# A decoder layer on one core: the expert weights are split inside the loop instead of in front of it, and delta is made ahead of half of the rank counts

## The chip, the cores and the metric

One core of a Trainium2 chip runs the whole kernel in one launch. The metric is device microseconds of that core, the median over the runs of a kernel. TensorE is called PE here, VectorE DVE, ScalarE ACT, GpSimd POOL; SP is the engine that issues most of the transfers. DMA queues named ACTq and SPq are filled by ACT and SP.

## The reference, cut to what matters

The layer works on x, 4 batches of 256 tokens of width 256 (1024 tokens in all), and has three parts.

```python
# sparse attention: only the tokens with the largest importance keep their keys and values
importance = (x @ Wi + bi)[..., 0]
mask = (importance > threshold) or among the 32 largest        # threshold: 52nd largest of a batch
q = x @ Wq + bq;  k = (x @ Wk + bk) * mask;  v = (x @ Wv + bv) * mask
x1 = layernorm(x + softmax(q k^T / 4) v @ Wo + bo)             # 16 heads of width 16
# a state-space scan over the second input, gated by x1
u     = silu(causal_conv(in_proj_w @ ctx))                     # 256 channels x 256 steps x 4 batches
delta = softplus(dt_proj_w @ dt_lo + dt_proj_b)                # dt_lo, B, C: x_proj_w @ u
state = state * exp(delta * A) + (delta * u) * B               # 16 states for each channel
y     = (sum over the states of state * C + D * u) * silu(x1)
x2 = layernorm(x1 + y)
# a mixture of 8 experts, the two best of each token
mixed = sum over 2 experts of gate_e * gelu(x2 @ expert_w[e] + expert_b[e])
out = layernorm(x2 + mixed @ out_w + out_b)
```

All is fp32. The 8 expert weights are 2 MB in all. For accuracy the expert products are made of a high part and a low part: high is the weight rounded to the matmul's short format, low is the weight minus high. `ew_hi` and `ew_lo` hold them, 128 partitions x 4096 values each.

## The kernel before, in words

Each engine has its own instruction stream, written out by hand, and the streams meet at semaphores (`wait_ge`). Within a stream the order is fixed: an instruction whose semaphore is not there yet holds everything behind it on its engine. There are three stages.

**The preamble.** SP and ACT issue all loads at once. PE makes the convolution's input, the importances and the queries; DVE makes the convolution and u; then two strands cross on DVE. One is the **rank counts**: `count(t)` for the 8 tiles of 128 tokens compares every token with all of its batch (two L918 instructions and one L920 each, with an accumulated sum); from the counts come the ranks and `onehot` (L963 to L969), the matrix that selects 52 tokens of each batch. PE multiplies x by `onehot` (L430, L434), ACT copies the result, PE makes the keys and values of the selected tokens (L444, L458). The other strand is **delta**: PE's `delta_proj`, DVE's `clamped` (L945), ACT's Exp and Ln (L724, L730), DVE's `delta` (L973) and `du` = delta x u (L977). In its gaps ACT rounds the expert weights (`weight_high`, L677, four pieces of 1024 columns, read from the buffers `hs` and `dBu`, which the scan needs later), then the expert biases (`bias_high`, L681). POOL subtracts: four pieces of `ew_lo` (L1259), the low part of the biases (L1263), then the router's (L1266).

**The loop**, 16 iterations k: two passes of 8 over the two halves of the tokens, each iteration two of the 16 states. For e = 0, 1 (the channel halves), POOL makes `dBu` = B x du (L1275, 128 x 1024), ACT makes `dA` (L665), DVE runs the scan (L998) and multiplies by C (`times_c`, L1004, from PSUM). DVE (e = 0, L1010) and POOL (e = 1, L1249) add the two states, and PE adds the sums up in PSUM (`state_sum`, L327). Each iteration also carries one stage of attention for one tile: scores (PE L342), maximum (DVE L1016), shift, exponentials (ACT L830), turn (PE L362), mix with the values (L371), output projection (L384), first residual (DVE L1038) and its statistics (L1042, L1046), POOL's reciprocal root (L1236, L1237, L1283), ACT's normalisation and tanh (L761, L774), DVE's gate (L1051). In POOL's iteration k the order is: dBu(k, 0); the reciprocal root for tile k - 5; dBu(k, 1); `add_pair(k - 1)`; one tile of x + bias (L1289). dBu(k, e) waits for the scan (k - 1, e), so it stands beside the end of DVE's iteration k - 1. ACT's iteration k ends with the normalisation and tanh of tile k - 4. DVE's own order is scan(k, 0), residual, scan(k, 1), statistics, maximum, times_c(k, 0), gate, times_c(k, 1), its add.

**The experts.** From iteration 12 on, PE multiplies with `ew_hi` and `ew_lo` (`expert_pair`, L523 to L527), ACT applies gelu (L796), DVE mixes (L1126, L1128); after the loop this stage goes on alone to the end, with the last norm and the stores on SP's queue.

What the change touches: SP's list of loads (L240 to L255), PE's preamble (L412 to L436) and the first expert product (L507), ACT's `weight_high` and `bias_high` and their places (L674 to L731) and its loop (L804), DVE's preamble (L954 to L977), POOL's preamble (L1256 to L1264) and its loop (L1268).

Of the kernel before, what the change touches and what calls it, by code (L numbers as in the profile page):

```python
# [66 lines left out]
def decoder_layer(nc, ctxT, pkA, dtpT, pkC, xT, x, wq, wk, wv, wo, rows, headones, sel, bo, ob, ew, rw, ow, eb, rb, out):  # L67
    with ExitStack() as ctx:
        def sb(name, shape, dt=F32):
            return ctx.enter_context(nc.sbuf_tensor(name, shape, dt))  # L70
# [61 lines left out]
        hs = sb("hs", [P, 2, TOK])  # L132
        ew_in = [buf[:, q, :] for buf in (hs, dBu) for q in range(2)]
        s_eb = du[BIAS:P, :, :].rearrange("p e t -> p (e t)")
# [39 lines left out]
        x2h = [sb(f"x2h{i}", [P, HT, HC, P], F32R) for i in range(2)]  # L174
        x2l = [sb(f"x2l{i}", [P, HT, HC, P], F32R) for i in range(2)]
        lg = sb("lg", [P, HT, E])
        cmp1 = imp[:, 0:HT * E * E].rearrange("p (t i j) -> p t i j", t=HT, i=E)
# [36 lines left out]
        psm_ok = [sem(f"psm{e}_ok") for e in range(2)]  # L214
        ew_ld = [sem(f"ld_ew{q}") for q in range(4)]
        dve_step, pool_step, stored = sem("dve_step"), sem("pool_step"), sem("stored")
# [23 lines left out]
        @block.sync  # L240
        def _(sp):
            for dst, src, n in ((a[:], pkA, "pkA"), (s_ctxT[:], ctxT, "ctxT"), (s_xT[:], xT, "xT"),
                                (s_dtpT[32:32 + DR, :], dtpT, "dtpT"), (s_sel[:], sel, "sel")):
                sp.dma_start(dst, src).then_inc(L[n], 16)
            for q in range(4):
                sp.dma_start(ew_in[q], ew[:, q // 2, (q % 2) * TOK:(q % 2 + 1) * TOK]).then_inc(ew_ld[q], 16)
            for dst, src, n in ((s_eb, eb, "eb"), (s_x[:], x, "x"), (s_wk[:], wk, "wk"), (s_wv[:], wv, "wv"),
                                (s_wo[:], wo, "wo")):
                sp.dma_start(dst, src).then_inc(L[n], 16)
            sp.wait_ge(qt_mm, 4)  # L250
            sp.dma_start(s_ow[:], ow).then_inc(L["ow"], 16)
# [7 lines left out]
        def _(pe):  # L259
# [163 lines left out]
            for k in range(HC):  # L423
                if k == 1:
                    pe.wait_ge(delta_ok, 1)
                    bcast_c(0)
                for b in range(B):
                    for q in range(2):
                        t = 2 * b + q
                        pe.matmul(psA[:, 1, (k * B + b) * SLOTS:(k * B + b + 1) * SLOTS], s_x[:, t, k * P:(k + 1) * P],  # L430
                                  onehot[:, t, :], start=q == 0, stop=q == 1)
# [75 lines left out]
            def expert_pair(i):  # L507
                t, q = i // (E // 2), i % (E // 2)
                if i == 0:
                    pe.wait_ge(ebl_ok, 1)  # L510
                    pe.wait_ge(x2l_ok, HT)
                elif 2 <= i < UNITS:
                    pe.wait_ge(ge_ok, i - 1)
                elif UNITS <= i < UNITS + 4:
                    pe.wait_ge(ge_ok, UNITS)
                    pe.wait_ge(prod_ok, 2 * ITER)
                    if i == UNITS + 3:
                        pe.wait_ge(lg_ok, 2)
                elif i >= UNITS + 4:
                    pe.wait_ge(ge_ok, i - 3)  # L520
# [130 lines left out]
        def _(act):  # L651
# [22 lines left out]
            def weight_high(q):  # L674

                act.wait_ge(ew_ld[q], 16)
                act.copy(ew_hi[:, q // 2, (q % 2) * TOK:(q % 2 + 1) * TOK], ew_in[q]).then_inc(ewh_ok, 1)  # L677

# [25 lines left out]
            for e in range(2):  # L704
                act.wait_ge(xc_ok, e + 1)
                act.activation(th[:, e, :], xc[:, e, :], ACT.Tanh).then_inc(th_ok, 1)
                copy_q(1 + e)
            weight_high(0)

            for n in range(2):  # L710
# [3 lines left out]
                act.copy(stack[:, cols], psS[:, n, :]).then_inc(part1_ok, 1)  # L714
            weight_high(1)
            for n in range(2):
                act.wait_ge(rest_ok, n + 1)
                cols = slice(n * 512, (n + 1) * 512)
                act.copy(stack[64:128, cols], r1[64:128, cols]).then_inc(part2_ok, 1)
            weight_high(2)  # L720

            for e in range(2):
                act.wait_ge(spm_ok, e + 1)
                act.activation(spe[:, e, :], spm[:, e, :], ACT.Exp).then_inc(spe_ok, 1)  # L724
                if e == 0:
                    weight_high(3)
            bias_high()
            for e in range(2):
# [75 lines left out]
            for k in range(ITER):  # L804
# [41 lines left out]
                if 0 <= k - LAG - 2 < NT:  # L846
                    norm1(k - LAG - 2)
                    gate_tanh(k - LAG - 2)
                if k == MOE0 - 1:
                    copy_logits(0)  # L850
# [31 lines left out]
        def _(dve):  # L882
# [70 lines left out]
            clamped(1)  # L953
            for t in range(2, NT):  # L954
                count(t)
            dve.wait_ge(count_ok, 3 * NT)
            dve.wait_ge(aexp_ok, 1)
            dve.tensor_scalar(aneg[:, :], aexp[:, :], -1.0, None, ALU.mult).then_inc(aneg_ok, 1)
            for e in range(2):
                i = dve.tensor_scalar(diagD[:, e, :], ident, a[:, A_D + e:A_D + e + 1], None, ALU.mult)  # L960
            i.then_inc(diag_ok, 1)

            link(dve.tensor_tensor(rank[:, :], gtc[:, :], eqc[:, :], ALU.add))  # L963
# [6 lines left out]
                              rk[:, :].unsqueeze(2).to_broadcast([P, NT, SLOTS]), ALU.is_equal).then_inc(onehot_ok, 1)  # L970
            for e in range(2):
                dve.wait_ge(spl_ok, e + 1)
                dve.scalar_tensor_tensor(delta[:, e, :], delta_in(e), a[:, A_DTB + e:A_DTB + e + 1], spm[:, e, :],  # L973
                                         ALU.add, ALU.max).then_inc(delta_ok, 1)
                dve.wait_ge(delta_ok, e + 1)
                dve.wait_ge(ebl_ok, 1)
                dve.tensor_tensor(du[:, e, :], delta[:, e, :], u[:, e, :], ALU.mult).then_inc(du_ok, 1)  # L977

# [246 lines left out]
        def _(pool):  # L1225
# [29 lines left out]
            pool.wait_ge(prep_ok, 1)  # L1255
            for q in range(4):  # L1256
                pool.wait_ge(ewh_ok, q + 1)
                part = slice((q % 2) * TOK, (q % 2 + 1) * TOK)
                pool.tensor_tensor(ew_lo[:, q // 2, part], ew_in[q], ew_hi[:, q // 2, part].bitcast(F32),  # L1259
                                   ALU.subtract).then_inc(ewl_ok, 1)  # L1260
            pool.wait_ge(ebh_ok, 1)
            pool.wait_ge(ewl_ok, 4)
            pool.tensor_tensor(eb_st[32:33, :], s_eb[32:33, :], eb_st[32:33, :].bitcast(F32), ALU.subtract).then_inc(ebl_ok, 1)  # L1263
# [4 lines left out]
            for k in range(ITER):  # L1268
# [18 lines left out]
                if 1 <= k <= NT:  # L1287
                    pool.wait_ge(xsel_mm, 1)
                    pool.tensor_tensor(xb[:, k - 1, :], s_x[:, k - 1, :], s_bo[:, :], ALU.add).then_inc(xb_ok, 1)  # L1289
                if k == MOE0 - 1:  # L1290
                    rstd(mv2, ve2, rs2, 0, rs2_ok, mv2_ok, HT)
# [80 lines left out]
```

## Time and profile before

| what | us |
|---|---|
| median of 3 runs (lowest, highest) | 335.83 (334.91, 338.42) |
| the profiled execution: its span from first to last instruction | 336.1 |
| preamble: start to the first scan | 0 to 55.68 |
| loop, iterations 0 to 11 and 12 to 15 with experts | from 55.68 to about 265 |
| experts alone, last norm, stores | to 336.1 |
| DVE busy, share of the span | 287.3, 85% |
| POOL busy, share of the span | 180.3, 54% |
| ACT busy, share of the span | 151.3, 45% |

The profiled execution has no other time of its own than its span, 0.3 us above the median of the runs and inside their spread. A busy time in this trace is the time from an instruction's start to its end; an instruction that has started and is then held counts as busy, so the length of one instruction against the usual length of its kind tells how long it was held. In brackets stands the idle time of the engine in front of an instruction and what ended it.

### The profile page before, as it was taken

What the parts mean: (1) busy time and instruction counts of PE and PEld (TensorE: products, weight loads), DVE (VectorE), ACT (ScalarE), POOL (GpSimd) and SP (SyncE); (2) the same over time, 40 slices, a digit from 0 to 9 for tenths busy, and PEclk for the clock granted to TensorE, in tenths of its full rate; (3) what the DMA queues carried; (4) which work ended last, traced back from release to release, by engine and by line L of the source; (5) the groups of instructions that cost most, each with busy time, mean ns of one, the idle gap of its engine ahead of it and who ended that gap; (6) DMA issues with size and microseconds to landing.
All of it is one profiled execution on the core that took longest, in us unless ns stands there. A gap on an engine that the chain in (4) does not pass through costs nothing.

```text
span 336.1 us, 3000 instructions
## 1 busy us (share of the span) xinstructions
PE 258.8 (77%) x898; PEld 149.1 (44%) x908; DVE 287.3 (85%) x381; ACT 151.3 (45%) x249; POOL 180.3 (54%) x116
## 2 busy tenths in 40 slices
PE   1998429796599869779956961598775999999991
PEld 0442119442166446465542721134332576566661
DVE  0699998899889999998997799999999899666563
ACT  1068763546256645353843533345671224532321
POOL 0007726799599998568944468593771133011101
PEclk9997655589679976785995997569799799999998
DMA  8990000000000000000000000000000000000000
GB/s 289 401 324 4 32 0 2 1 0 0 0 0 2 0 1 2 1 0 1 0 2 0 0 0 0 0 3 0 0 0 0 1 0 18 17 16 18 16 16 31
DMA packets 3905, 10.04 MB, mean 30 GB/s; under 512 B 601, under 2 KB 1889, under 8 KB 3442
## 3 DMA queue, kind: packets, MB, share of 16 engines
q1 hardware_dynamic: 3120, 8.68, 7.3%
q10 hardware_dynamic: 770, 1.18, 1.0%
q8 instruction: 7, 0.11, 0.1%
q14 instruction: 8, 0.07, 0.1%
HBM read 8.81 MB, written 1.05 MB: 29 GB/s over the span
## 4 chain that ended last, share of the span: by engine, by line
PE 37%; DVE 29%; issue 19%; POOL 11%; DMA 2%; ACT 1%; POOLq 0%; SPq 0%; DVEq 0%
POOL dBu L1275 6%; PE psS L327 5%; DVE hs L998 4%; PE psA L525 4%; POOL psm L1249 3%; DVE hs L1004 3%; DVE bdK L920 3%; PE psA L527 3%; PE psA L526 2%; DVE xc L898 2%; PE psA L523 2%; PE psA L547 2%; DVE bdK L918 2%; DMA s_ctxT<-in_ctxT 2%; PE psS L525 2%
## 5 line engine op out<-in xcount | busy, mean ns | idle before, releaser
L1275 POOL TENSOR_TENSOR dBu<-Bb,du 128x1024 f32<-128x1024 f32 x32 | 95.8, 3002 | 24.0 <-DVE hs L998 17.6
L998 DVE TENSOR_TENSOR_SCAN hs<-dA,dBu 128x1024 f32<-128x1024 f32 x32 | 89.0, 2797 | 4.8 <-POOL dBu L1275 2.2
L665 ACT ACTIVATE dA<-delta,aneg 128x510 f32<-128x510 f32 x64 | 42.4, 711 | 34.5 <-DVE hs L998 31.3
L1236 POOL TENSOR_SCALAR ve<-mv 128x1 f32<-128x1 f32 (+1 forms) x18 | 5.8, 320 | 72.9 <-DVE mv L1033 54.5
L1128 DVE SCALAR_TENSOR_TENSOR s_wk<-s_xT,gates,s_wk 128x256 f32<-128x256 f32 x56 | 34.0, 607 | 9.7 <-ACT s_xT L796 8.3
L1249 POOL TENSOR_TENSOR psm<-hs 128x512 f32<-128x512 f32 x16 | 27.0, 1688 | 20.3 <-PE psS L327 10.6
L1004 DVE TENSOR_TENSOR hs<-hs,psS 128x1024 f32<-128x1024 f32 x32 | 37.9, 1201 | 0.0
L327 PE MATMUL psS<-psm,s_pkC 128*128 128x512 f32 x56 | 37.1, 753 | 0.4 <-POOL psm L1249 0.4
L672 ACT COPY Bb<-psB 128x512 f32<-128x512 f32 x32 | 18.6, 582 | 28.4 <-PE psB L305 16.4
L796 ACT ACTIVATE s_xT<-psA 128x512 f32<-128x512 f32 x24 | 14.2, 597 | 31.7 <-PE psA L527 31.7
L525 PE MATMUL psA<-ew_hi,x2h 128*128 128x512 f32 x48 | 21.5, 448 | 0.0
L1010 DVE TENSOR_TENSOR psm<-hs 128x512 f32<-128x512 f32 x12 | 17.7, 1475 | 2.0 <-PE psS L327 2.0
L527 PE MATMUL psA<-ew_hi,x2l 128*128 128x512 f32 x48 | 19.0, 395 | 0.0
L526 PE MATMUL psA<-ew_lo,x2h 128*128 128x512 f32 x48 | 18.9, 394 | 0.0
L371 PE MATMUL psA<-Vbd,PT 104*128 104x34 f32 x128 | 15.2, 274 | 4.6 <-DVE th L1038 4.6
L342 PE MATMUL psA<-bdK,QT 128*128 128x416 f32 x32 | 14.1, 568 | 6.0 <-issue 6.0
L371 PEld LDWEIGHTS psA<-Vbd,PT 104*128 104x128 f32 x128 | 15.3, 192 | 7.2 <-issue 7.0
L1259 POOL TENSOR_TENSOR ew_lo<-hs,ew_hi 128x1024 fp32r<-128x1024 f32 x2 | 4.7, 2350 | 25.7 <-ACT ew_hi L677 25.7
L1289 POOL TENSOR_TENSOR s_x<-s_x,s_bo 128x256 f32<-128x256 f32 x8 | 17.7, 2214 | 0.0
L333 PE MATMUL psS<-hs,s_pkC 128*128 128x512 f32 x16 | 10.4, 784 | 9.3 <-DVE hs L1004 9.3
L305 PE MATMUL psB<-stack,s_sel 128*128 128x512 bf16 x24 | 11.6, 482 | 5.6 <-ACT Bb L672 5.6
L327 PEld LDWEIGHTS psS<-psm,s_pkC 128*128 128x128 f32 x56 | 11.1, 233 | 7.5 <-issue 5.5
(198 smaller groups left out, 527.4 us busy)
## 6 DMA issues: line engine op xcount, KB each, us to landing
s_xT<-in_xT SPq DMA_DIRECT2D x1, 1024.0 KB, 8.7
s_sel<-in_sel SPq DMA_DIRECT2D x1, 1024.0 KB, 10.4
hs<-in_ew SPq DMA_DIRECT2D x2, 512.0 KB, 12.0
dBu<-in_ew SPq DMA_DIRECT2D x2, 512.0 KB, 13.8
s_x<-in_x SPq DMA_DIRECT2D x1, 1024.0 KB, 18.2
out<-th SPq DMA_DIRECT2D x8, 128.0 KB, 1.7
s_pkC<-in_pkC ACTq DMA_DIRECT2D x1, 577.5 KB, 4.3
s_ctxT<-in_ctxT SPq DMA_DIRECT2D x1, 512.0 KB, 5.8
```

The lines of the kernel that those rows point to most:

```text
L327: pe.matmul(yps[e], ident, psm[:, e, :], start=False, stop=k % NPAIR == NPAIR - 1).then_inc(sum_mm, 1)
L371: mm = pe.matmul(psA[:, 2, P + 34 * j:P + 34 * (j + 1)], PT[:, j, :], Vbd[:, (un // 2) * PAIRS + j, :, :], start=True, stop=True)
L525: pe.matmul(dst, x2h[t // HT][:, t % HT, m, :], ew_hi[:, m, cols], start=False, stop=False)
L526: pe.matmul(dst, x2h[t // HT][:, t % HT, m, :], ew_lo[:, m, cols], start=False, stop=False)
L527: mm = pe.matmul(dst, x2l[t // HT][:, t % HT, m, :], ew_hi[:, m, cols], start=False, stop=m == HC - 1)
L665: x_ = act.activation(o, i, ACT.Exp, scale=aneg[:, e * NS + 2 * p + j:e * NS + 2 * p + j + 1])
L672: act.copy(Bb[:, k % 2, j * 512:(j + 1) * 512], psB[:, :]).then_inc(bb_ok, 1)
L998: dve.tensor_tensor_scan(hs[:, e, :], dA[:, e, :, :, :].rearrange("p j b l -> p (j b l)"), dBu[:, e, :], 0.0, ALU.mult, ALU.add).then_inc( ...
L1004: dve.tensor_tensor(hs[:, e, :], hs[:, e, :], cps.rearrange("p n l -> p (n l)"), ALU.mult).then_inc(prod_ok, 1)
L1128: ins = dve.scalar_tensor_tensor(o, src, g, o, ALU.mult, ALU.add)
L1249: pool.tensor_tensor(psm[:, 1, :], hs[:, 1, 0:512], hs[:, 1, 512:1024], ALU.add).then_inc(psm_ok[1], 1)
L1275: pool.tensor_tensor(dBu[:, e, :].rearrange("p (j l) -> p j l", j=2), Bb[:, k % 2, :].rearrange("p (j l) -> p j l", j=2), du[:, e, hb * 51 ...
```

## The change

The staging through `hs` and `dBu` is dropped. A new buffer `ew_st` of 128 x 512 values (256 KB) takes one eighth of the weights at a time. Its first load goes at the end of SP's first list of loads, and load q + 1 waits until POOL has subtracted piece q. ACT rounds piece q at the end of its loop iteration q + 1, POOL subtracts it at the end of its iteration q + 2. So the pieces run in ACT's iterations 1 to 8 and POOL's iterations 2 to 9. ACT rounds the biases earlier, in the place of the first weight piece. On DVE the instructions for `aneg` and `diagD`, two of the six remaining counts, then delta and du stand in front of the other four counts. PE's first broadcast of C moves in front of the selection. PE's first expert product also waits for the eighth subtraction.

```diff
-        ew_in = [buf[:, q, :] for buf in (hs, dBu) for q in range(2)]
+        ew_st = sb("ew_st", [P, 512])
 # SP
-            for q in range(4):
-                sp.dma_start(ew_in[q], ew[:, q // 2, (q % 2) * TOK:(q % 2 + 1) * TOK]).then_inc(ew_ld[q], 16)
             for dst, src, n in ((s_eb, eb, "eb"), (s_x[:], x, "x"), (s_wk[:], wk, "wk"), (s_wv[:], wv, "wv"),
                                 (s_wo[:], wo, "wo")):
                 sp.dma_start(dst, src).then_inc(L[n], 16)
+            sp.dma_start(ew_st[:, :], ew[:, 0, 0:512]).then_inc(ew_ld, 16)
             sp.wait_ge(qt_mm, 4)
             sp.dma_start(s_ow[:], ow).then_inc(L["ow"], 16)
+            for q in range(1, 8):
+                sp.wait_ge(ewl_ok, q)
+                sp.dma_start(ew_st[:, :], ew[:, q // 4, (q % 4) * 512:(q % 4 + 1) * 512]).then_inc(ew_ld, 16)
 # PE
             bcast_b(1, 1)
+            pe.wait_ge(delta_ok, 1)
+            bcast_c(0)
             pe.wait_ge(onehot_ok, 1)
...
             for k in range(HC):
-                if k == 1:
-                    pe.wait_ge(delta_ok, 1)
-                    bcast_c(0)
...
                 if i == 0:
                     pe.wait_ge(ebl_ok, 1)
+                    pe.wait_ge(ewl_ok, 8)
 # ACT
             def weight_high(q):
-                act.wait_ge(ew_ld[q], 16)
-                act.copy(ew_hi[:, q // 2, (q % 2) * TOK:(q % 2 + 1) * TOK], ew_in[q]).then_inc(ewh_ok, 1)
+                act.wait_ge(ew_ld, 16 * (q + 1))
+                act.copy(ew_hi[:, q // 4, (q % 4) * 512:(q % 4 + 1) * 512], ew_st[:, :]).then_inc(ewh_ok, 1)
...
-            weight_high(0)
+            bias_high()
...   # weight_high(1), (2), (3) and bias_high() leave their places in the preamble
             for k in range(ITER):
                 if 0 <= k - LAG - 2 < NT:
                     norm1(k - LAG - 2)
                     gate_tanh(k - LAG - 2)
+                if 1 <= k < 9:
+                    weight_high(k - 1)
 # DVE
             clamped(1)
-            for t in range(2, NT):
-                count(t)
-            dve.wait_ge(count_ok, 3 * NT)
...   # aneg, diagD
+            count(2)
+            count(3)
+            for e in range(2):
+                dve.wait_ge(spl_ok, e + 1)
+                ...   # delta(e)
+                dve.wait_ge(delta_ok, e + 1)
+                dve.wait_ge(ebl_ok, 1)
+                ...   # du(e)
+            for t in range(4, NT):
+                count(t)
+            dve.wait_ge(count_ok, 3 * NT)
...   # ranks and onehot; behind them stood delta and du
 # POOL
-            for q in range(4):
+            def weight_low(q):
                 pool.wait_ge(ewh_ok, q + 1)
-                part = slice((q % 2) * TOK, (q % 2 + 1) * TOK)
-                pool.tensor_tensor(ew_lo[:, q // 2, part], ew_in[q], ew_hi[:, q // 2, part].bitcast(F32),
+                part = slice((q % 4) * 512, (q % 4 + 1) * 512)
+                pool.tensor_tensor(ew_lo[:, q // 4, part], ew_st[:, :], ew_hi[:, q // 4, part].bitcast(F32),
                                    ALU.subtract).then_inc(ewl_ok, 1)
             pool.wait_ge(ebh_ok, 1)
-            pool.wait_ge(ewl_ok, 4)
...
                 if 1 <= k <= NT:
                     ...   # x + bias of tile k - 1
+                if 2 <= k < 10:
+                    weight_low(k - 2)
```

## Rows read from the trace of the kernel before

**Rows 1.** The page, part 1: busy time, share of the span, instructions of each engine.
```profile
PE 258.8 (77%) x898; PEld 149.1 (44%) x908; DVE 287.3 (85%) x381; ACT 151.3 (45%) x249; POOL 180.3 (54%) x116
```

**Rows 2.** Timeline, ACT and POOL in the preamble: start, length, instruction, idle before.
```profile
23.24 1.03 ACT L677 CAST ew_hi<-hs 128x1024 fp32r<-128x1024 f32 x1
...
24.42 2.35 POOL L1259 TENSOR_TENSOR ew_lo<-hs,ew_hi 128x1024 fp32r<-128x1024 f32 x1 [23.50 <-ACT ew_hi L677]
...
31.39 5.42 POOL L1259 TENSOR_TENSOR ew_lo<-dBu,ew_hi 128x1024 fp32r<-128x1024 f32 x2
...
37.04 1.90 ACT L681 CAST ho_eb<-du 64x2048 fp32r<-64x2048 f32 x1
...
39.01 4.49 POOL L1263 TENSOR_TENSOR ho_eb<-du,ho_eb 1x2048 fp32r<-1x2048 f32 x1 [2.20 <-ACT ho_eb L681]
...
40.25 2.19 ACT L730 ACTIVATE xc<-th,onescol 128x1024 f32<-128x1024 f32 x2
```

**Rows 3.** Timeline, DVE and PE in the preamble, the same stretch.
```profile
24.35 0.47 DVE L918 TENSOR_SCALAR_CACHE_REDUCE bdK<-s_ctxT,impc 128x256 f32<-128x256 f32 x1
...
24.75 2.30 DVE L920 SCALAR_TENSOR_TENSOR bdK<-s_ctxT,impc,s_pkC 128x256 f32<-128x256 f32 x1
...
27.46 5.97 PE L297 MATMUL psS<-psm,Pm 8*128 8x512 f32 x8 [1.11 <-ACT psm L713]
...
30.94 3.66 DVE L952 TENSOR_TENSOR stack<-psm,stack 32x512 bf16<-32x512 f32 x2
...
36.63 0.48 DVE L920 SCALAR_TENSOR_TENSOR bdK<-s_ctxT,impc,s_pkC 128x256 f32<-128x256 f32 x1
...
39.05 4.74 DVE L920 SCALAR_TENSOR_TENSOR bdK<-s_ctxT,impc,s_pkC 128x256 f32<-128x256 f32 x1
```

**Rows 4.** Timeline, the one-hot matrix, delta, du, and PE beside them.
```profile
49.14 0.59 DVE L969 TENSOR_TENSOR onehot<-s_pkC,rk 128x416 f32<-128x416 f32 x1
...
49.65 1.28 DVE L973 SCALAR_TENSOR_TENSOR delta<-psS,s_pkA,xc 128x1024 f32<-128x1024 f32 x1
...
50.96 1.22 DVE L977 TENSOR_TENSOR du<-delta,u 128x1024 f32<-128x1024 f32 x1
...
53.24 1.06 PE L313 MATMUL psS<-stack,s_sel 128*128 128x512 bf16 x2
...
53.42 2.34 DVE L977 TENSOR_TENSOR du<-delta,u 128x1024 f32<-128x1024 f32 x1
```

**Rows 5.** Timeline, PE and DVE in loop iterations 0 and 1.
```profile
66.85 0.13 PEld L313 LDWEIGHTS psS<-stack,s_sel 128*128 128x128 bf16 x2 [1.51 <-DVE hs L1004]
...
72.37 1.12 PE L327 MATMUL psS<-psm,s_pkC 128*128 128x512 f32 x2
...
75.73 2.87 DVE L1010 TENSOR_TENSOR psm<-hs 128x512 f32<-128x512 f32 x1
```

**Rows 6.** Timeline, the DVE's scans in iterations 5 to 7.
```profile
115.38 3.15 DVE L998 TENSOR_TENSOR_SCAN hs<-dA,dBu 128x1024 f32<-128x1024 f32 x1
...
127.73 3.40 DVE L998 TENSOR_TENSOR_SCAN hs<-dA,dBu 128x1024 f32<-128x1024 f32 x1
...
132.13 4.00 DVE L998 TENSOR_TENSOR_SCAN hs<-dA,dBu 128x1024 f32<-128x1024 f32 x1
...
142.03 3.16 DVE L998 TENSOR_TENSOR_SCAN hs<-dA,dBu 128x1024 f32<-128x1024 f32 x1
```

**Rows 7.** Timeline, POOL and ACT in iterations 3, 5 and 6.
```profile
92.38 2.74 POOL L1249 TENSOR_TENSOR psm<-hs 128x512 f32<-128x512 f32 x1 [3.38 <-PE psS L327]
...
119.01 4.33 POOL L1275 TENSOR_TENSOR dBu<-Bb,du 128x1024 f32<-128x1024 f32 x1
...
131.71 0.42 ACT L774 ACTIVATE s_x<-th 128x256 f32<-128x256 f32 x1
...
137.54 0.19 POOL L1236 TENSOR_SCALAR ve<-mv 128x1 f32<-128x1 f32 x1 [3.56 <-DVE mv L1046]
```

**Rows 8.** DMA issues: tile and source, engine, KB, median us to landing.
```profile
s_wq<-in_ow SPq DMA_DIRECT2D x1, 256.0 KB, 2.8
```

More of the change, by code:

```diff
@@ L214, in decoder_layer @@
         psm_ok = [sem(f"psm{e}_ok") for e in range(2)]
-        ew_ld = [sem(f"ld_ew{q}") for q in range(4)]
+        ew_ld = sem("ld_ew")
         dve_step, pool_step, stored = sem("dve_step"), sem("pool_step"), sem("stored")
@@ L714, in _ @@
                 act.copy(stack[:, cols], psS[:, n, :]).then_inc(part1_ok, 1)
-            weight_high(1)
             for n in range(2):
@@ L719, in _ @@
                 act.copy(stack[64:128, cols], r1[64:128, cols]).then_inc(part2_ok, 1)
-            weight_high(2)
             for e in range(2):
@@ L724, in _ @@
                 act.activation(spe[:, e, :], spm[:, e, :], ACT.Exp).then_inc(spe_ok, 1)
-                if e == 0:
-                    weight_high(3)
-            bias_high()
             for e in range(2):
@@ L961, in _ @@
             i.then_inc(diag_ok, 1)
+            count(2)
+            count(3)
+            for e in range(2):
+                dve.wait_ge(spl_ok, e + 1)
+                dve.scalar_tensor_tensor(delta[:, e, :], delta_in(e), a[:, A_DTB + e:A_DTB + e + 1], spm[:, e, :],
+                                         ALU.add, ALU.max).then_inc(delta_ok, 1)
+                dve.wait_ge(delta_ok, e + 1)
+                dve.wait_ge(ebl_ok, 1)
+                dve.tensor_tensor(du[:, e, :], delta[:, e, :], u[:, e, :], ALU.mult).then_inc(du_ok, 1)
+            for t in range(4, NT):
+                count(t)
+            dve.wait_ge(count_ok, 3 * NT)
             link(dve.tensor_tensor(rank[:, :], gtc[:, :], eqc[:, :], ALU.add))
@@ L970, in _ @@
                               rk[:, :].unsqueeze(2).to_broadcast([P, NT, SLOTS]), ALU.is_equal).then_inc(onehot_ok, 1)
[L971 to L977, printed above, removed]
             def block_values():
```

## The prediction, made from the kernel before alone

> **What bounds the kernel now.** I read the page first: DVE is busy for 85% of the span, POOL for 54%, ACT for 45% [rows 1]. That makes DVE the suspect and POOL look free, but the timeline shows instructions that last far longer than their kind. In the preamble a count's L920 on 128x256 takes 0.48 us; one takes 2.30 and one 4.74, each beside a long POOL instruction: L1259 of 2.35 at 24.42 and L1263 of 4.49 at 39.01 [rows 2, 3]. A scan of 2.2 us lasts 4.00 when POOL is in dBu, and a dBu of 2.35 lasts 4.33 when DVE is in a scan [rows 6, 7]. So a DVE instruction with two inputs from SBUF and a POOL instruction exclude each other: they share a resource (below, the port), which the one that asks first holds to its end. DVE's work on PSUM (L1004, L1016, L945) goes on beside POOL. The Trainium skill (GPSIMD Engine Reference, 8. Key points) says that POOL shares its SBUF interfaces with VectorE and conflicts with instructions that have two SBUF inputs. What bounds the preamble and iterations 0 to 11 is therefore the port with the order in which the two engines ask for it, and PE's chain where DVE waits for a sum. ACT is on that path in few places.
>
> **The preamble, what goes.** L1259 x4 leaves POOL, 4 x 2.35 = 9.4 us and more where it was held; on DVE it cost 2.30 - 0.47 = 1.8 (L920 at 24.75) and 3.66 - 2 x 0.65 = 2.4 (L952 at 30.94) [rows 2, 3]. The bias subtraction L1263 no longer meets the L920 at 39.05: another 4.74 - 0.48 = 4.3. Together 8.5 us of holding in front of `onehot`.
>
> **The preamble, what comes.** ACT's bias_high takes 1.90 where weight_high(0) took 1.03 [rows 2]: from about 23.3 to 25.2, still ahead of ACT's next input, so it costs ACT nothing. But it starts the 4.49 us of L1263 at about 25.3, and count(1) reaches its L920 at about 26.0: held to 29.8, 3.8 us. PE's second delta_proj waits for DVE's L941 behind it; eight such matmuls took 5.97, of which the second half follows that release [rows 3], so DVE waits some 1.2 us for it; then for Ln, 1.1 an instruction [rows 2], about 0.6. Delta and du now stand in front of four counts: 2 x (1.28 + 1.22) = 5.0 [rows 4]. And du being ready sets off POOL's two dBu at about 46 (as soon as the router's low part is done), just where the L920 of count(4) and count(5) come: they are held 2.2 and 1.6, about 3.7 together. Sum for `onehot`: 49.1 - 8.5 + 3.8 + 1.8 + 5.0 + 3.7 = 54.9, and 55.1 with the gaps between instructions: **6.0 us later**, while delta and du come 8 to 10 us earlier.
>
> **Which of the two counts?** The first scan still stands behind `onehot` in DVE's order, so it begins at about 55.8, as before. It finds both dBu ready: scan(0, 1) is done about 4 us sooner. But PE's selection, keys, skip_sum and the first state_sum hang on `onehot` in order. They come 6.0 later, less about 0.6 for the broadcast of C that now lies ahead and 0.95 for one that no longer waits [rows 4, 5]: 4.5 later. state_sum(0, 0) then ends at 73.5 + 4.5 = 78.0. DVE's add of iteration 1 needs it and would be done at 78.7; before, held by POOL, it ended at 75.73 + 2.87 = 78.6 [rows 5]. The values for attention come 4.5 later as well and arrive, by my estimate, about when DVE gets to them. **The preamble gives 0.** Bounds: if PE were not in the way, DVE and POOL need from 55.7 the port for 4 scans (8.8), 4 dBu (9.4), 2 adds each (2.6) = 76.5, a gain of 2.1; if the holding goes worse (one more dBu ahead of an L920 or a scan), a loss of 2.3.
> The trace has the one-input count L918 running its usual 0.47 with L1259 beside it [rows 3], so I let the L918 pass POOL. The Trainium skill (VectorE: DVE Perf Modes, Mode 2x_2P) says that fp32 tensor_scalar from SBUF can take both read ports, which would hold L918 too; the sum would then be up to 0.8 longer.
>
> **The loop.** Eight pieces of 512 columns: half of 2.35, so 1.2 us each on POOL [rows 2], 9.4 in all, every one needing the port. ACT adds half of 1.03, say 0.6, a piece, in iterations where it idles half its time: 0. The eight loads take about 2.8 us each by the row of the same size [rows 8]; SP has nothing else to do there (the stores come at the end), the load is issued at POOL's subtraction and wanted by ACT at the end of the same iteration number, a period of 12 us later, so it is covered, and would cost only if it took over 9 us. By the Trainium skill (DMA: Bandwidth & Descriptors) a transfer has about 2 us of fixed cost, so eight small ones waste more than four large; by that estimate it is 2.6 us a piece and as much hidden. What each subtraction costs depends on POOL's slack in its iteration:
> - k = 2: behind it POOL idles 3.38 for PE [rows 7]. Cost 0.
> - k = 3, 4, 5 and 8: POOL goes from one instruction into the next; its dBu is held behind the scan (4.33 [rows 7]) and its second dBu follows the first and the small root operations. The subtraction comes in front of all that: 1.2 each, and in k = 3 some 1.5, since the late dBu lets a scan slip in front of POOL's add. Sum 5.1.
> - k = 6 and 7: here dBu(k+1, 0) went ahead of scan(k, 1), which lasted 4.00, and POOL then idled 3.56 for the statistics behind that scan [rows 6, 7]. The iteration took 142.03 - 127.73 = 14.3 against 12.35 for iteration 5, where the scan went first [rows 6]. With the short subtraction in between, the scan goes ahead of dBu: 12.35 + 1.2 and some holding, about 13.8. Gain 0.5 each, 1.0.
> - k = 9: between 0 and 1.2; 0.5, as POOL has slack but scan(9, 0) stands beside it.
>
> Sum 5.1 - 1.0 + 0.5 = **+4.6**. Bounds: full price for all, +9.4; and below nothing, since k = 6 and 7 could fall back to 12.35, 2 x 1.95 = -3.9, if all other pieces are hidden. Behind iteration 12 nothing changes; PE's added wait for the eighth piece is for work done in POOL's iteration 9, three iterations ahead of its first expert product. The shift is carried to the end.
>
> **Forecast:** 336.1 + 0 + 4.6 = **340.7 us**. The profiled span of 336.1 is 0.3 above the median of 335.83, which I leave in the sum.
>
> **Rivals.** *A, faster: the subtraction turns the order round at the port.* Place: the end of POOL's iterations 3 to 9. If it mostly runs while DVE is on PSUM, it is free, and in k = 6 and 7 scan(k, 1) goes ahead of dBu: -3.9; with the preamble's best, -2.1: 336.1 - 6.0 = 330.1. For it: the 3.56 of idle POOL. Against: three of the pieces fall where POOL has no idle time. It decides from the point where two or more of k = 3, 4, 5, 8 are free. *B, hidden:* part of that, pieces cost about 0.3 each, preamble -2: about 336.5. For it: POOL idles 46% of the span; against: that idle time lies mostly after 185. *C, the hand-over between ACT and POOL:* ACT's piece for k = 6 stands behind its tanh, which ends at 131.71 + 0.42 = 132.1 [rows 7], so it is ready at 132.7, while POOL could subtract from 131.6: POOL waits 1.1, with add and dBu queued behind it, DVE's scans behind these and PE's sums behind those. If that hits where there is no slack, every piece costs its full price: 336.1 + 9.4 = 345.5. *D, it doesn't do what it says:* delta isn't earlier because L920, POOL or Ln hold it; that is in the bounds of the preamble, since delta isn't what binds.
>
> **Chances:** the forecast (own range 337.5 to 343.5) 0.48, A 0.15, B 0.23, C 0.14. A measurement of this kernel tells about 1%, 3.4 us, from no change. Faster by over 1% (below 332.5) is A with a little of B: 0.17. Slower by over 1% (above 339.2) is C and most of the forecast: 0.55. Within: 0.28. The range takes the forecast and B whole and part of A and C: 331.5 to 345.
>
> **What would show it.** After the change: an L920 near 26.0 of about 4.2 us and two near 46 and 50 of over 1.5; `onehot` at 55 with delta before 42; L1010 of iteration 1 waiting for L327 at about 78; POOL's add near 92.4 as before [rows 7], with less idle time in front; periods of 13 to 13.8 in iterations 3 to 5 and just under 14 in 6 and 7; scan(6, 1) near 2.3 instead of 4.00. I am wrong if `onehot` comes before 53 (then the preamble gains), if POOL's idle time in front of L1236 merely shrinks by 1.2 a piece with the periods as they were (B), or if POOL waits for ACT's cast in front of most pieces (C).

## The result, and the profile after

The changed kernel takes 341.26 us (median of 4 runs, 339.77 to 341.44), the kernel before 335.61 in the same comparison; the ratio is 1.016 with a 95% interval of 1.0107 to 1.0213. It is slower, by about 5.6 us.

Its profiled execution has a span of 339.6 us and took 341.44, so 1.8 us lie outside the span. Ahead of the prediction I took the old kernel's span of 336.1 for its own time; with the same 1.8 it was an execution of about 338, one of the longer ones. I therefore profiled the kernel before once more (`e0_before`): 335.79 us, span 334.0. Where "before" is compared below, it is this one.

The changed kernel's page, part 1 (busy time, answers to [rows 1]), and from its view of groups the one of the new subtraction (line, engine, operation, count, busy, mean ns, idle before and its releasers):

```profile
PE 265.2 (78%) x898; PEld 153.0 (45%) x908; DVE 285.8 (84%) x381; ACT 151.6 (45%) x253; POOL 179.7 (53%) x120
...
L1259 POOL TENSOR_TENSOR ew_lo<-ew_st,ew_hi 128x512 fp32r<-128x512 f32 x8 | 19.8, 2470 | 4.2 <-DVE hs L998 2.2 <-ACT ew_hi L679 1.9
```

A subtraction of 512 columns is 1.27 us when nothing holds it; the mean of 2.47 says that most are held for about as long again. DVE's busy time has hardly changed (287.3 before). As before, busy time tells little here; the stages do. The view of stretches (start:end, length, busy time and count of PE, PE's loads, DVE, ACT, POOL, then PE's granted clock, DMA share, GB/s) is cut at the end of scan(3, 0), at the start of scan(11, 0) and at the start of the last scan. A granted clock of 1.00 is the upper of its two levels, 2.4 GHz; 0.50 is the lower, 1.2 GHz; numbers between them are means over both. The changed kernel:

```profile
0.00:94.84 94.84, 65.07 (x185) 33.10 (x189) 73.12 (x101) 44.35 (x69) 36.90 (x25) 0.78 0.22 77
94.84:206.92 112.08, 92.40 (x351) 58.23 (x356) 104.01 (x103) 57.28 (x100) 92.19 (x58) 0.75 0.05 15
206.92:261.72 54.80, 40.59 (x106) 18.75 (x106) 54.03 (x54) 26.39 (x41) 37.90 (x18) 0.77 0.00 0
261.72:339.60 77.88, 67.19 (x260) 42.92 (x258) 54.65 (x127) 23.58 (x44) 12.69 (x20) 0.97 0.04 14
```

The kernel before, second profile, cut at the same scans:

```profile
0.00:94.25 94.25, 65.57 (x171) 32.63 (x174) 78.69 (x100) 45.30 (x68) 48.96 (x27) 0.73 0.26 94
94.25:199.16 104.91, 87.79 (x368) 54.44 (x373) 98.74 (x104) 56.20 (x96) 83.96 (x52) 0.83 0.00 1
199.16:253.98 54.82, 37.41 (x103) 17.42 (x104) 54.05 (x55) 26.71 (x42) 37.91 (x18) 0.81 0.00 0
253.98:334.00 80.02, 69.07 (x257) 43.75 (x257) 54.77 (x127) 23.15 (x44) 12.26 (x20) 0.93 0.04 14
```

The first stretch is 0.6 longer (94.84 and 94.25). The second, the loop with the pieces, is 7.2 longer. The third is equal. The last, all experts, is 2.1 **shorter**. 0.6 + 7.2 - 2.1 = 5.7, the whole difference within rounding.

**The preamble.** Timeline of DVE in the changed kernel; it answers to [rows 3, 4]:

```profile
25.93 4.05 DVE L918 SCALAR_TENSOR_TENSOR bdK<-s_ctxT,impc,s_pkC 128x256 f32<-128x256 f32 x1
...
40.06 1.28 DVE L961 SCALAR_TENSOR_TENSOR delta<-psS,s_pkA,xc 128x1024 f32<-128x1024 f32 x1 [0.70 <-ACT xc L726]
...
45.77 2.48 DVE L918 SCALAR_TENSOR_TENSOR bdK<-s_ctxT,impc,s_pkC 128x256 f32<-128x256 f32 x1
...
48.98 1.76 DVE L918 SCALAR_TENSOR_TENSOR bdK<-s_ctxT,impc,s_pkC 128x256 f32<-128x256 f32 x1
...
54.42 0.59 DVE L976 TENSOR_TENSOR onehot<-s_pkC,rk 128x416 f32<-128x416 f32 x1
```

and of POOL, which answers to [rows 2]:

```profile
25.19 4.50 POOL L1263 TENSOR_TENSOR ho_eb<-du,ho_eb 1x2048 fp32r<-1x2048 f32 x1 [24.27 <-ACT ho_eb L683]
...
45.62 4.84 POOL L1275 TENSOR_TENSOR dBu<-Bb,du 128x1024 f32<-128x1024 f32 x2
```

The count at 25.93 is held by the bias subtraction for 3.6 us more than its 0.48, two later ones by the dBu for 2.0 and 1.3, delta begins at 40.06 instead of 49.65, and `onehot` at 54.42 instead of 49.14. What that does to iteration 1, on DVE and on PE (answers to [rows 5]):

```profile
78.10 0.69 DVE L1010 TENSOR_TENSOR psm<-hs 128x512 f32<-128x512 f32 x1 [4.29 <-PE psS L329]
```

```profile
76.86 1.12 PE L329 MATMUL psS<-psm,s_pkC 128*128 128x512 f32 x2
```

DVE idles 4.29 us for state_sum(0, 0), which ends at 78.0. Its add is done at 78.8; before, it was done at 78.6.

**The loop.** POOL in iterations 5 and 6 of the changed kernel (answers to [rows 7]):

```profile
119.19 2.71 POOL L1289 TENSOR_TENSOR s_x<-s_x,s_bo 128x256 f32<-128x256 f32 x1
...
121.86 3.24 POOL L1259 TENSOR_TENSOR ew_lo<-ew_st,ew_hi 128x512 fp32r<-128x512 f32 x1
...
125.06 2.35 POOL L1275 TENSOR_TENSOR dBu<-Bb,du 128x1024 f32<-128x1024 f32 x1
...
127.49 0.25 POOL L1236 TENSOR_SCALAR ve<-mv 128x1 f32<-128x1 f32 x1
...
131.02 1.72 POOL L1249 TENSOR_TENSOR psm<-hs 128x512 f32<-128x512 f32 x1
```

The subtraction is asked for at 121.86, held by scan(5, 1) to about 123.8, and only then does dBu(6, 0) follow. No instruction has idle time in front of it: each is late by what stands before it. The loads are not in the way. Transfers of the changed kernel (tile, queue, count, KB, median us to landing):

```profile
ew_st<-in_ew SPq DMA_DIRECT2D x8, 256.0 KB, 2.7
```

and in the whole loop POOL waits 1.9 us for ACT's casts (the group above).

### The profile page after: what moved, and what is told of

Same layout as the page of the kernel before. It is cut to its first block, busy times and chain, and to the rows that moved or that the text cites. A ratio compares the mean times of both kernels' runs of the same rounds, so it can differ in the third digit from the quotient of the medians.

```text
span 339.6 us, 3010 instructions
## 1 busy us (share of the span) xinstructions
PE 265.2 (78%) x898; PEld 153.0 (45%) x908; DVE 285.8 (84%) x381; ACT 151.6 (45%) x253; POOL 179.7 (53%) x120
## 4 chain that ended last, share of the span: by engine, by line
PE 28%; DVE 28%; POOL 25%; issue 14%; ACT 2%; DMA 2%; POOLq 0%; SPq 0%; DVEq 0%; ACTq 0%
POOL dBu L1275 9%; POOL psm L1249 6%; DVE hs L998 5%; POOL ew_lo L1259 5%; POOL s_x L1289 4%; PE psA L527 3%; DVE bdK L918 3%; DVE hs L1004 3%; DVE s_wk L1128 2%; PE psA L529 2%; PE psA L528 2%; DVE xc L896 2%; PE psA L525 2%; PE psA L549 2%; PE psS L323 2%
## 5 line engine op out<-in xcount | busy, mean ns | idle before, releaser
L1275 POOL TENSOR_TENSOR dBu<-Bb,du 128x1024 f32<-128x1024 f32 x32 | 86.2, 2705 | 26.9 <-DVE hs L998 20.5
L998 DVE TENSOR_TENSOR_SCAN hs<-dA,dBu 128x1024 f32<-128x1024 f32 x32 | 85.4, 2688 | 4.3 <-ACT dA L667 1.8
L329 PE MATMUL psS<-psm,s_pkC 128*128 128x512 f32 x56 | 39.6, 800 | 0.3 <-POOL psm L1249 0.3
L1249 POOL TENSOR_TENSOR psm<-hs 128x512 f32<-128x512 f32 x16 | 28.6, 1785 | 17.3 <-DVE hs L1004 9.6
L792 ACT ACTIVATE s_xT<-psA 128x512 f32<-128x512 f32 x24 | 14.3, 598 | 32.9 <-PE psA L529 32.9
L1010 DVE TENSOR_TENSOR psm<-hs 128x512 f32<-128x512 f32 x12 | 20.2, 1684 | 6.2 <-PE psS L329 6.2
L373 PE MATMUL psA<-Vbd,PT 104*128 104x34 f32 x128 | 17.3, 294 | 7.0 <-DVE th L1038 7.0
L1259 POOL TENSOR_TENSOR ew_lo<-ew_st,ew_hi 128x512 fp32r<-128x512 f32 x8 | 19.8, 2470 | 4.2 <-DVE hs L998 2.2
L373 PEld LDWEIGHTS psA<-Vbd,PT 104*128 104x128 f32 x128 | 17.2, 212 | 9.9 <-issue 9.8
L1263 POOL TENSOR_TENSOR ho_eb<-du,ho_eb 1x2048 fp32r<-1x2048 f32 x1 | 4.5, 4504 | 24.3 <-ACT ho_eb L683 24.3
L1289 POOL TENSOR_TENSOR s_x<-s_x,s_bo 128x256 f32<-128x256 f32 x8 | 15.7, 1968 | 0.0
L307 PE MATMUL psB<-stack,s_sel 128*128 128x512 bf16 x24 | 12.3, 514 | 4.3 <-ACT Bb L674 4.3
L329 PEld LDWEIGHTS psS<-psm,s_pkC 128*128 128x128 f32 x56 | 11.8, 243 | 7.3 <-issue 6.1
## 6 DMA issues: line engine op xcount, KB each, us to landing
out<-th SPq DMA_DIRECT2D x8, 128.0 KB, 1.7
```

The lines of the kernel that those rows point to most:

```text
L329: pe.matmul(yps[e], ident, psm[:, e, :], start=False, stop=k % NPAIR == NPAIR - 1).then_inc(sum_mm, 1)
L373: mm = pe.matmul(psA[:, 2, P + 34 * j:P + 34 * (j + 1)], PT[:, j, :], Vbd[:, (un // 2) * PAIRS + j, :, :], start=True, stop=True)
L998: dve.tensor_tensor_scan(hs[:, e, :], dA[:, e, :, :, :].rearrange("p j b l -> p (j b l)"), dBu[:, e, :], 0.0, ALU.mult, ALU.add).then_inc( ...
L1249: pool.tensor_tensor(psm[:, 1, :], hs[:, 1, 0:512], hs[:, 1, 512:1024], ALU.add).then_inc(psm_ok[1], 1)
L1259: pool.tensor_tensor(ew_lo[:, q // 4, part], ew_st[:, :], ew_hi[:, q // 4, part].bitcast(F32), ALU.subtract).then_inc(ewl_ok, 1)
L1275: pool.tensor_tensor(dBu[:, e, :].rearrange("p (j l) -> p j l", j=2), Bb[:, k % 2, :].rearrange("p (j l) -> p j l", j=2), du[:, e, hb * 51 ...
```

## The experiments

Each kernel's stages, in us, cut as above, from its own profiled execution, beside its median:

| kernel | median | ratio to before (95%) | to scan(3, 0) | loop to 11 | 11 to last scan | rest |
|---|---|---|---|---|---|---|
| before, first profile | 335.61 | | 94.1 | 107.9 | 55.0 | 79.2 |
| e0_before | 335.10 | 0.998 (0.993 to 1.003) | 94.3 | 104.9 | 54.8 | 80.0 |
| changed | 341.26 | 1.016 (1.011 to 1.021) | 94.8 | 112.1 | 54.8 | 77.9 |
| e1_small | 336.37 | 1.002 (0.998 to 1.006) | 93.7 | 106.4 | 55.0 | 79.1 |
| e2_order | 337.34 | 1.004 (1.000 to 1.008) | 92.1 | 110.2 | 55.0 | 79.1 |
| e3_double | 347.45 | 1.035 (1.028 to 1.042) | 94.3 | 117.9 | 54.8 | 77.9 |
| e4_dve | 339.75 | 1.009 (1.005 to 1.013) | 95.5 | 108.4 | 55.0 | 80.0 |
| e5_bias | 336.93 | 1.002 (0.999 to 1.006) | 91.4 | 108.4 | 54.8 | 77.9 |
| e6_all | 333.31 | 0.991 (0.988 to 0.995) | 89.6 | 108.4 | 54.8 | 79.9 |
| e6_again | 331.64 | 0.987 (0.981 to 0.993) | 88.2 | 110.6 | 54.8 | 77.9 |
| e7_order_alone | 340.78 | 1.013 (1.007 to 1.019) | 97.1 | 109.1 | 54.7 | 77.9 |
| e8_before_bias | 331.26 | 0.989 (0.984 to 0.994) | 89.9 | 104.8 | 54.8 | 80.0 |
| e9_loop_bias | 335.21 | 0.997 (0.994 to 1.000) | 90.0 | 110.9 | 54.8 | 77.9 |

A profile is one execution, and not always one near the median: that of e5_bias is the shortest of ten (334.40), those of e2_order, e4_dve, e9_loop_bias and e6_again are the longest of theirs (338.17, 340.66, 335.48 and 333.47). e6_all and e6_again are the same kernel, and their loops differ by 2.2 us, their last stages by 2.0. A difference of one stage between two profiles is no finer than that unless the rows themselves show where it arises.

**e0_before**, no edit. 

> The kernel before once more, to see what its profiled execution varies by. If the 336.1 us span shown ahead of the prediction was an ordinary execution, this one's span is again near 336.1 and the ratio 1.00. The changed kernel took 5.6 us more by its median while its span is only 3.5 us longer; if the first profile was a long execution, this span comes out near 334.

Span 334.0, so the first profile was of a longer execution. Where: in iterations 6 and 7. DVE's scans there, in the second profile (answers to [rows 6]):

```profile
128.39 3.40 DVE L998 TENSOR_TENSOR_SCAN hs<-dA,dBu 128x1024 f32<-128x1024 f32 x1
...
132.03 2.44 DVE L998 TENSOR_TENSOR_SCAN hs<-dA,dBu 128x1024 f32<-128x1024 f32 x1
...
141.01 3.41 DVE L998 TENSOR_TENSOR_SCAN hs<-dA,dBu 128x1024 f32<-128x1024 f32 x1
```

and POOL beside them (answers to [rows 7]):

```profile
129.60 2.72 POOL L1289 TENSOR_TENSOR s_x<-s_x,s_bo 128x256 f32<-128x256 f32 x1
...
132.28 4.35 POOL L1275 TENSOR_TENSOR dBu<-Bb,du 128x1024 f32<-128x1024 f32 x1
...
136.71 0.19 POOL L1236 TENSOR_SCALAR ve<-mv 128x1 f32<-128x1 f32 x1
```

Here scan(6, 1) asks at 132.03, 0.25 us ahead of dBu(7, 0), and lasts 2.44; the dBu is held, 4.35, POOL doesn't idle, and the iteration takes 12.6. In [rows 6] the scan asked at 132.13, half a microsecond behind the dBu, and the iteration took 14.3. One program, two orders at the port, 3 us between them.

What sets the order is in the rows as well. Scan(6, 1) stands behind the residual, which needs PE's output projection. In the first profile:

```profile
129.92 1.82 PE L384 MATMUL psA<-s_wo,OT 128*128 128x256 f32 x4
...
131.79 0.42 DVE L1038 TENSOR_TENSOR th<-psA,s_x 128x256 f32<-128x256 f32 x1 [0.65 <-PE psA L384]
```

and in the second:

```profile
129.76 1.03 PE L384 MATMUL psA<-s_wo,OT 128*128 128x256 f32 x4
```

The same four matmuls take 1.82 or 1.03 us. From the start of scan(6, 0) to the residual PE's granted clock is 0.53 in the first profile and 0.92 in the second. In the first, DVE waits 0.65 us for PE and so comes behind the dBu; in the second it does not wait. The single runs of the kernel before, 81 in all, lie from 333.95 to 336.75 (56 of them) and from 337.18 to 338.71 (25), with none between. One of each kind was profiled; that the others differ in the same way is not shown.

**e1_small.** The subtractions cut to 8 columns (POOL zeroes the rest of `ew_lo` at the start, so the low part of the expert weights is left out):

```diff
-                part = slice((q % 4) * 512, (q % 4 + 1) * 512)
-                pool.tensor_tensor(ew_lo[:, q // 4, part], ew_st[:, :], ...
+                part = slice((q % 4) * 512, (q % 4) * 512 + 8)
+                pool.tensor_tensor(ew_lo[:, q // 4, part], ew_st[:, 0:8], ...
```

> The changed kernel with each of POOL's eight subtractions in the loop cut to 8 of 512 columns; the other columns of ew_lo are zeroed by POOL in the first microseconds, so the low part of the expert weights is left out of the result. Loads, casts, waits and the preamble stay. Theory (port time of the subtractions makes the loss): about 336.5 us, 4 to 5 below the changed kernel, and the period of iterations 3 to 8 about 1.2 us shorter. Rival (the hand-over of the pieces between SP, ACT and POOL makes it): stays at 340 to 341. Rival (the preamble makes it): stays at 340 to 341 too, with the scan of iteration 2 late.

336.37. The loop's stretch:

```profile
93.71:200.15 106.44, 90.40 (x368) 55.02 (x373) 99.47 (x104) 59.83 (x103) 82.59 (x59) 0.81 0.05 15
```

106.44 against 112.08, with all loads, casts and waits still there. By these profiles the time of the subtractions makes 5.6 of the loop's 7.2 us, by the medians 4.9 of the 5.6 us in all. Of the 5.6, 4.9 arise from iteration 5 on. The hand-over, the eight small instructions and the order at the port share the remaining 1.5.

**e3_double.** The same subtraction twice in a row.

> The changed kernel with each of POOL's eight subtractions made twice, 1.2 us of port time more a piece. If every piece in the loop costs its full time: 9.6 us more, 351. Theory (about half is covered by POOL's slack): the second one finds less slack than the first, so 6 to 9.6 more, 347 to 351. If pieces are hidden (the loss lies elsewhere): under 2 more, 341 to 343.

347.45, 6.2 more, at the low end of what was expected; the loop's stretch:

```profile
94.29:212.23 117.94, 93.01 (x354) 57.30 (x359) 94.92 (x104) 57.89 (x101) 106.48 (x66) 0.76 0.05 14
```

5.9 more for seven pieces, while the stretch ahead of it is no longer although the first piece is doubled too. So the first piece costs nothing even when doubled, and the second helping of each other one costs 0.8 on average for 1.3 us of work.

**e4_dve.** The same subtraction in DVE's stream instead of POOL's, between times_c(k, 0) and times_c(k, 1):

```diff
+                if 2 <= k < 10:
+                    weight_low(k - 2)      # dve.tensor_tensor, 128x512
```

> The changed kernel with the eight subtractions in the loop made by DVE (between the two products with C) instead of POOL. DVE does such a 128x512 sum in 0.65 us, POOL in 1.2. Theory (what a piece costs is the time for which the shared port is held): 7 pieces x 0.55 less, about 337.4 us. Rival (what counts is POOL's own queue, which waits and works in order): all of the loop's 8 us come back, 333 to 334. Rival (DVE's stream is what binds, POOL's work is beside it): DVE gets 8 x 0.65 more and nothing comes back, 341 or more.

339.75, not 337.4. The total missed, the stages tell why:

```profile
0.00:95.46 95.46, 63.40 (x172) 31.60 (x175) 73.50 (x101) 41.91 (x66) 33.11 (x23) 0.77 0.22 76
95.46:203.87 108.41, 89.87 (x364) 55.70 (x370) 102.34 (x111) 59.61 (x103) 83.99 (x52) 0.80 0.05 15
203.87:258.89 55.02, 39.80 (x107) 18.11 (x106) 54.26 (x54) 26.71 (x42) 37.66 (x18) 0.80 0.00 0
258.89:338.90 80.01, 69.03 (x257) 43.75 (x257) 54.66 (x127) 23.25 (x44) 12.68 (x20) 0.93 0.04 14
```

The loop's stretch is 3.7 shorter than in the changed kernel, as expected of a shorter hold of the port (3.9). But the first piece, free on POOL in iteration 2, isn't free on DVE (the stretch ahead is 0.6 longer), and the last one is 2.1 longer. This profile is of the longest of ten executions (336.0 to 340.66), so it supports the theory for the loop and no more.

**e2_order.** onehot in front of delta and du again, in the changed kernel, and PE's first broadcast of C back in its old place:

```diff
-            # delta, du
             for t in range(4, NT):
                 count(t)
 ...         # ranks, onehot
+            # delta, du
```

> The changed kernel with the rank counts and onehot back in front of delta and du on DVE, and PE's first broadcast of C back in its old place; the loop keeps the eight pieces. Theory (the preamble's saved holding is real, but the order gives it back): onehot at about 45.5 us instead of 54.4, first scan near 51, the whole 4 to 5 us below the changed kernel, 336 to 337. Rival (PE's chain does not bind iterations 0 and 1, delta does): delta and du come 8 us later, so no gain or a loss, 341 or more.

337.34, 3.9 below the changed kernel. DVE's `onehot` and second du (timeline):

```profile
45.94 0.59 DVE L970 TENSOR_TENSOR onehot<-s_pkC,rk 128x416 f32<-128x416 f32 x1
...
50.21 2.35 DVE L978 TENSOR_TENSOR du<-delta,u 128x1024 f32<-128x1024 f32 x1
```

onehot is 8.5 us earlier and du(1) 6.4 later than in the changed kernel, and it gains. Scan(2, 0) begins at 75.5 instead of 78.9. In iterations 0 and 1 it is the order that loses, and early delta does not make up for it.

**e7_order_alone.** The kernel before with the new order of DVE and PE, the weights still split in the preamble.

> The kernel before (weights split in the preamble) with only DVE's new order: two counts, delta, du, four counts, onehot, and PE's broadcast of C in front. Theory: POOL's bias subtraction still holds DVE to 43.5, then 5.0 of delta and du and about 3.7 of counts held by dBu come in front of onehot: onehot at about 57, the start of iteration 2 some 2 later: about 337.5 us. Rival (early delta helps by itself): 333 or less.

340.78: more than expected. DVE (timeline):

```profile
39.41 4.62 DVE L919 SCALAR_TENSOR_TENSOR bdK<-s_ctxT,impc,s_pkC 128x256 f32<-128x256 f32 x1
...
47.73 2.93 DVE L966 TENSOR_TENSOR du<-delta,u 128x1024 f32<-128x1024 f32 x1
...
58.25 0.59 DVE L977 TENSOR_TENSOR onehot<-s_pkC,rk 128x416 f32<-128x416 f32 x1
```

onehot comes at 58.25 (57 expected; du is held too), scan(3, 0) ends 2.8 late. On top, the loop's stretch took 109.08 with the same instructions as in `e0_before` (104.91):

```profile
97.08:206.16 109.08, 92.25 (x365) 58.10 (x369) 98.02 (x104) 55.03 (x95) 79.88 (x52) 0.80 0.00 1
```

That 4.2 I didn't expect. It is of the kind that the two profiles of the kernel before differ by: in iterations 4 to 6 DVE's residual waits 1.00, 1.61 and 1.33 us for PE's output projection, which it does not in `e0_before`, and from 118 to 124 PE's granted clock is 0.56. What lowers the clock there is open; no run was made for it.

**e5_bias.** The changed kernel with the biases early:

```diff
 # SP: (s_eb, eb, "eb") ahead of (s_sel[:], sel, "sel")
 # ACT
+            bias_high()
             act.wait_ge(L["pkC"], 16)
...
-            bias_high()
```

> The changed kernel with the expert biases loaded ahead of in_sel and rounded by ACT before the importances, so that POOL's 4.5 us subtraction on one partition runs near 15 to 19.5 us, when DVE reads PSUM. Theory (the L918 held for 4.05 us at 25.93 is on the path that makes onehot): onehot at about 51, everything 3 to 3.6 us earlier, about 337.8. Rival (delta_proj, the loads or Ln take the place of that hold): under 1 us, 340 to 341.

336.93, 4.3 less where 3 to 3.6 were expected; onehot at 51.27, the first stretch 3.4 shorter. The hold at 25.93 was on the path. The loop's stretch of 108.4 is from the shortest of ten executions and says nothing about the edit.

**e8_before_bias.** The same edit in the kernel **before**, with L1263 first in POOL's list, and nothing else.

> The kernel before with one edit: the expert biases are loaded ahead of in_sel, rounded by ACT ahead of the importances, and their low part subtracted by POOL at about 15 to 19.5 us, first in its list. The weights are split in the preamble as before. Theory (of all that POOL's splitting held on DVE, the 4.3 us under the one-partition bias subtraction at 39 us were the removable part, and it needed no work in the loop): onehot at about 45, the loop 4 us earlier, 331.5 to 332.5. Rival (delta, Ln or PE's queries take the place of the hold): onehot above 47, 334 to 336.

331.26, ratio 0.989: 4.4 us below the kernel before. ACT, POOL and DVE (timeline):

```profile
13.62 1.90 ACT L681 CAST ho_eb<-du 64x2048 fp32r<-64x2048 f32 x1 [7.14 <-DMA du<-in_eb]
...
15.66 4.53 POOL L1257 TENSOR_TENSOR ho_eb<-du,ho_eb 1x2048 fp32r<-1x2048 f32 x1 [14.74 <-ACT ho_eb L681]
...
44.98 0.59 DVE L969 TENSOR_TENSOR onehot<-s_pkC,rk 128x416 f32<-128x416 f32 x1
```

ACT rounds the biases as soon as they land, POOL subtracts while DVE works on PSUM and holds nothing, and onehot is at 44.98 instead of 49.14. Its first two stretches:

```profile
0.00:89.91 89.91, 65.15 (x171) 32.49 (x174) 74.52 (x100) 45.24 (x68) 49.27 (x27) 0.76 0.28 98
89.91:194.69 104.78, 89.36 (x365) 55.52 (x371) 98.71 (x105) 56.50 (x96) 83.87 (x52) 0.81 0.00 1
```

**e9_loop_bias** (e2_order with the biases early).

> The old order of the counts, the biases early, and the eight pieces in the loop on POOL: e2_order with e5_bias. If the two gains add: 337.3 - 4.3 = 333. Against e8_before_bias it shows what the split in the loop is worth once the biases are out of the way: the preamble is freed of 4.2 us more of holding, the loop pays about 8 for seven pieces, so 1 to 3 us above e8_before_bias.

335.21, not 333: the two gains don't add, since the early biases give 2.1 here and gave 4.3 in e5_bias. It is 4.0 above e8_before_bias, where 1 to 3 were expected. Taking the weights out of the preamble brings onehot to 43.83, only 1.2 earlier, though they held DVE for some 4 us: in the place of the holds DVE now idles 0.33, 0.52, 1.39 and 0.81 us between 26 and 34 for ACT's casts and PE's delta_proj, against 0.20 in e8_before_bias. By scan(3, 0) the 1.2 is gone too (90.04 and 89.91). The loop pays 6.1.

**e6_all** and **e6_again** (old order, biases early, subtractions on DVE).

> The order of the counts as before (onehot, then delta), the biases early, the subtractions in the loop on DVE: e2_order, e5_bias and e4_dve together. If the three add up: 337.3 - 3.5 - 3.9 = 329.9 us, 5.5 below the kernel before. If PE's chain takes over once the port has slack: 332 to 334.

333.31, better than both kernels, but not the sum of the three (329.9). It lies where the rival said (332 to 334), but these stages don't show that rival's cause, PE's chain: the loop's stretch is 108.4, as in e4_dve, and the last one 79.9, on its long side.

> e6_all once more, beside the two others on one chip: 333.3 again. By the theory e8_before_bias is below it by 1 to 2, since it pays nothing in the loop.

331.64, 1.7 below its own first result of 333.31, which I had expected again. Its ratio of 0.987 can't be told from the 0.989 of e8_before_bias, which I had expected to be 1 to 2 us ahead. The simplest of the faster versions is e8_before_bias: one load moved, one cast and one subtraction earlier.

## Why the prediction was right, and where it was not

The direction and the total (340.7 against 341.26) were right, the total partly by luck, because errors cancel: the loop cost 3.2 more than forecast, the last stage gave back 2.1 that was not forecast, and the base of 336.1 was 0.5 above the median of 335.61. 340.7 + 3.2 - 2.1 - 0.5 = 341.3.

- **The port** as what bounds the preamble and iterations 0 to 10: right; e1_small, e3_double and e4_dve's loop follow its price. The measured 4.05 for the count at 25.93 was predicted as about 4.2. What the Trainium skill (GPSIMD Engine Reference, 8. Key points) says of instructions with two SBUF inputs, this trace bears out with that count, and with the scan of 4.00 us.
- **onehot 6.0 later** (54.9 to 55.1): 54.42, so 5.3 later. The second hold by a dBu was 1.3, not 1.6.
- **The preamble gives 0**, PE's sums bind: right, DVE's add waited to 78.10. The sum ended at 78.0 as forecast, but by two misses of 0.7 that cancel: onehot was 5.3 later and not 6.0, and PE's chain made up 0.8 of it and not 1.5. That L918 passes POOL: it did, a count at 25.52 (L916 in the new numbering) ran its 0.47 beside L1263. The two-port rule of the Trainium skill (VectorE: DVE Perf Modes, Mode 2x_2P) is about tensor_scalar as such; L918 is the form that also writes out a sum, and for this form the trace decides: it is not held.
- **k = 2 free, k = 3, 4, 5 and 8 at full price, k = 9 at 0.5:** from the starts of the scans, 5 costs 1.2 (1.2 expected), 8 and 9 together 2.2 (1.7), 10 another 0.3. The loads were hidden, at 2.7 us each. Iterations 2 to 4 together cost 2.2 (2.7), but there the step failed and the sum came out by luck: 3 and 4 were forecast at 13 to 13.8 each, and took 10.5 and 16.1 (11.8 and 12.3 in e0_before). POOL's add, forecast near 92.4, began at 90.98. Scan(4, 0) and DVE's first residual in the changed kernel:

```profile
102.16 3.62 DVE L998 TENSOR_TENSOR_SCAN hs<-dA,dBu 128x1024 f32<-128x1024 f32 x1
...
108.46 0.42 DVE L1038 TENSOR_TENSOR th<-psA,s_x 128x256 f32<-128x256 f32 x1 [2.69 <-PE psA L386]
```

DVE waits 2.69 us for PE's output projection, a wait that neither the kernel before nor e1_small has in iteration 4 and that the prediction did not price. From the scan's start to the residual, in the changed kernel and in e0_before:

```profile
102.16:108.46 6.30, 6.27 (x18) 3.98 (x19) 3.62 (x2) 3.32 (x6) 5.46 (x4) 0.50 0.00 0
103.72:106.87 3.15, 2.70 (x17) 1.99 (x17) 3.15 (x2) 2.48 (x4) 3.15 (x2) 1.00 0.00 0
```

PE does about the same work in twice the time, at its lower clock level; before it, at 100.74, PE had been idle for 2.61 us for DVE's maximum. What brought the clock down, the new order or the piece, is not separated.
- **k = 6 and 7 gain 0.5 each:** this step failed. They cost 0.9 each. Their new length was near, 13.5 against about 13.8 forecast; the base was not. I took one execution's order at the port for the kernel's, and subtracted from its 14.3 us where the other profile has 12.6. The row that gave it away was there: iteration 5 with the same instructions took 12.35 [rows 6].
  Together the loop costs 7.8 with iteration 2, not 4.6: scan(2, 0) to scan(11, 0) is 128.0 against 120.2 in e0_before. Against the first profile, from which the prediction was made, it is 128.0 against 123.2, or 4.8.
- **"The shift is carried to the end":** this step failed too. The last stage was 2.1 shorter. Its first 10 us in the changed kernel:

```profile
261.72:271.72 10.00, 6.76 (x23) 3.44 (x21) 9.62 (x13) 2.71 (x5) 1.31 (x1) 1.00 0.00 1
```

and in e0_before:

```profile
253.98:263.98 10.00, 6.57 (x15) 3.08 (x16) 9.37 (x12) 1.71 (x4) 1.30 (x1) 0.83 0.00 1
```

PE's granted clock is 1.00 (2.4 GHz throughout) in the one and 0.83 in the other, and PE issues 23 matmuls instead of 15. In front of it, PE was busy for 40.6 us of 54.8 in the changed kernel and 37.4 of 54.8 in e0_before. Among the profiled executions the last stage takes either about 77.9 or 79.1 to 80.0, and the changed kernel, e3, e5, e6_again, e7 and e9 are on the short side. In the first 10 us behind the last scan, the clock is 1.00 in all six profiles of the short side and 0.83 in all seven others. What sets the clock there is open; I made no run for it.
- **The baseline:** 336.1 was the span of a longer execution, without the 1.8 us outside it, and 334.0 is that of one near the median.

Of the rivals, A and B (the pieces hidden) fell with e1_small and e3_double, and C (the hand-over) with 1.9 us of waiting for casts in all; C's price, the full one for every piece, is close to what the loop paid, but by the port and the wait in iteration 4, not by its mechanism.

## What to carry to other kernels

Move work off a busy preamble only into stretches where the resource it shares is idle, and look for that resource in instructions that last longer than their kind, not in the busy share of the engine that executes them: POOL at 54% had no room for seven times 1.2 us. Before spreading a large job, look for the small instruction that is badly placed: 4.5 us on one partition, moved from 39 to 16 us, gave 4.4 us with no cost in the loop. And of two results made on one engine, the one that the longest chain hangs on goes first, even if the other looks closer to the main loop.

## What the runs showed of the hardware that I had not expected

Less than a microsecond in who asks first for the port decides whether an iteration takes 12.6 or 14.3 us. What moved DVE by that much between the two profiles was PE's work in front of it: with a granted clock of 0.53 the four matmuls of an output projection took 1.82 us, with 0.92 they took 1.03. The same program went both ways in two profiles, and its executions take 334 to 339 us. So a stage that is bound by a port between two engines was still shifted by the clock of a third. A time summed from one profile of such a kernel carries that uncertainty even before anything is changed.
